# Weight loads of a two-layer gated cross-attention kernel go out turn by turn, and its opening is reordered

### Which function is being tuned?

```python
def layer(x, ctx, l):
    q = layernorm(x) @ Wq[l]                     # 8 x 112 x 256, 16 heads of 16
    k, v = kv_in(ctx, l) @ Wk[l], kv_in(ctx, l) @ Wv[l]   # kv_in: layer 0 normalises ctx, layer 1 does not
    p = softmax(masked(q @ k.T / 4))             # 8 x 16 x 112 x 375
    x = x + tanh(g_xattn[l]) * ((p @ v) @ Wo[l] + bo[l])
    z = quant(layernorm(x))                      # int8 (l = 0) or fp4 blocks of 16 (l = 1)
    h = quant(silu(z @ quant(Wg[l]).T) * (z @ quant(Wu[l]).T))   # 256 -> 704
    return x + tanh(g_ffn[l]) * (h @ quant(Wd[l]).T)

x = layer(layer(x, ctx, 0), ctx, 1)
```

### What does the change do?

All weight transfers leave the opening. `BULK` names what goes out at the end of each turn 0 to 5, behind that turn's last small transfer. The context load of a turn comes behind its placements, and three rows of bias (`ob`) with the last constant rows go out in turn 0. The projection bias and batch 2's context moments move on VectorE from the opening into turn 0 (`B`, `CM`); batch 0's values are multiplied behind batch 1's first products; the transposed context of batch 0 lies in `w4[0]`. The second context and layer 0's output weights change places in the queue, some small loads move to ScalarE's queue, and `w_raw`'s first half is split in two transfers. The int8 pieces become three in each of turns 1 to 6.

```diff
 ORDER = (
-    ("... PV4 PV5 M1 "
-     "S10 T8 T9 S11 PV6 PV7 M2 S12 I T10 T11 S13 PV8 PV9 S14 PV10 PV11 E S15 X0 X1 D C QX W1 W2 J A G Q K0 OUT"),
+    ("... PV4 PV5 M1 I0 "
+     "S10 T8 T9 S11 PV6 PV7 M2 I1 S12 T10 T11 S13 PV8 PV9 I2 S14 PV10 PV11 E S15 X0 X1 D C QX W1 W2 A G Q K0 OUT"),
...
-FIRST = "X0 X1 K0 K1 kh QX km Q qh qm R1 V0 V1 V2"
-SECOND = "XR X0 X1 QX Q K0"
+FIRST = "X0 X1 K0 K1 kh QX km Q qh qm R1"
+SECOND = "X0 X1 QX Q XR K0"
+FIRST_VALUES = "V0 V1 V2"
+FIRST_TURN = "qh S0 S1 K1 qm S2 V0 S3 kh V1 S4 V2 N0 B S5 km S6 S7 S8 CM S9 S10 R S11 S12 N1 S13 M0 S14 M1 S15 M2 X0 X1 C QX A Q K0"
...
-INT8_FIRST = 6
+INT8_EACH = 3
+BULK = {0: ("wT1_0",), 1: ("w4_0", "wT1_1"), 2: ("w4_1",), 3: ("w4_2", "wT1_2"), 4: ("w_q1", "w_k1", "w_v1"), 5: ("w_o1",)}
...
             def turn_transfers(l, turn):
                 s = attn[l]
-                if turn + 3 < NB:
-                    if l == 0:
-                        sp.wait_ge(s["k32_ready"], (turn + 1) * HALF)
-                    else:
-                        sp.wait_ge(s["v_mm"], (turn + 1) * KC)
+                if l and turn + 3 < NB:
+                    sp.wait_ge(s["v_mm"], (turn + 1) * KC)
                     load_context(l, turn + 3)
                 if turn + 1 < NB:
                     store_queries(s, turn + 1)
                     store_keys(s, turn + 1)
                     place_queries(s, turn + 1)
                     if l == 0:
+                        if turn == 1:
+                            sp.wait_ge(const_rows[0], 16 * (2 * NBUF + 3))
                         place_fill(s, turn + 1)
                     place_keys(s, turn + 1)
+                    if l == 0 and turn + 3 < NB:
+                        sp.wait_ge(s["k32_ready"], (turn + 2) * HALF)
+                        load_context(l, turn + 3)
+                    if l == 0 and turn == 0:
+                        sp.wait_ge(prologue_done, 1)
+                        for part in range(3):
+                            sp.dma_start(ob[part:part + 1, :, :], ob_parts[:, part]).then_inc(const_rows[0], 16)
+                        constant_rows(0, 2)
...
+            def bulk_load(name):
+                kind, n = name[:-1], int(name[-1])
+                if kind == "wT1_":
+                    if n:
+                        sp.wait_ge(wT1_loaded, 16 * n)
+                    sp.dma_start(wT1[n][:, :], a[f"ffn0_{n}"]).then_inc(wT1_loaded, 16)
...
+            load_keep(0, 1)
             sp.dma_start(w_raw[:, :, 2 * D:4 * D], a["w_attn0"][:, :, 2 * D:4 * D]).then_inc(rest_loaded, 16)
...
             place_queries(s, 0)
-            for n in range(3):
-                sp.dma_start(wT1[n][:, :], a[f"ffn0_{n}"]).then_inc(ffn_w_loaded[0], 16)
...
-            for n in range(3):
-                sp.dma_start(w4[n][:, :], a[f"ffn1_{n}"]).then_inc(ffn_w_loaded[1], 16)
...
+            sp.dma_start(craw[2][0:KP, :], a["ctx_n"][2]).then_inc(craw_loaded[2], 16)
+            load_keep(0, 2)
+            sp.wait_ge(projection_loaded, 32)
+            sp.dma_start(w_o[0][:, :, :], a["w_attn0"][:, :, 3 * D:4 * D]).then_inc(projection_loaded, 16)
             for turn in range(NB):
                 turn_transfers(0, turn)
+                for name in BULK.get(turn, ()):
+                    bulk_load(name)
...
                     query_mask()
                     gate_factors()
-                    projection_bias()
-                    dve.wait_ge(w0_scaled, 2 * 3)
-                    dve.tensor_copy(gm[0:1, 13:14], graw[0:1, 0:1]).then_inc(prologue_done, 1)
                     keys(0, 0, 1)
```

More of the change, by code:

```diff
@@ L83 @@
 LN_EXP_SET, SILU_SET = 6, 18
-LAG = {"T": -1, "PV": -1, "E": -1, "D": -1, "G": -1, "OUT": -1, "S": 0, "A": 0, "W": 0, "I": 0, "TV": 0, "TS": 0, "WT": 0, "C": 3, "R": 2, "R1": 1, "XR": 0,
+LAG = {"T": -1, "PV": -1, "E": -1, "D": -1, "G": -1, "OUT": -1, "S": 0, "A": 0, "W": 0, "I": 0, "TV": 0, "TS": 0, "WT": 0, "C": 3, "R": 2, "R1": 1, "XR": 0, "B": 0, "CM": 2, "I": 0,
        "K1": 1, "V": 1, "kh": 1, "km": 1, "qh": 1, "qm": 1, "N": 2, "M": 2, "X": 2, "QX": 2, "Q": 2, "K0": 2,
@@ L113, in turn_items @@
         names = DRAIN[l]
+    elif l == 0 and turn == 0:
+        names = FIRST_TURN
     elif l == 0 and turn == NB - 1:
@@ L118, in turn_items @@
     for name in names.split():
[L119 to L123, removed]
+        kind, k, n = item(name, turn)
+        if kind == "I":
+            if turn < NB - 1:
+                yield kind, (turn - 1) * INT8_EACH + k, 0
             continue
-        kind, k, n = item(name, turn)
         if kind == "W" and not 2 <= turn < NB:
@@ L235, in build_program @@
         ctxT0 = take(128, [HALF, SK])
+        first_ctxT = w4[0][:, 0:HALF * SK].rearrange("p (f n) -> p f n", f=HALF)
         xT = take(128, [HALF, SQ])
@@ L307, in build_program @@
         craw_loaded, w_raw_loaded = [sem(f"craw_loaded{i}") for i in range(NBUF)], sem("w_raw_loaded")
-        tokens_and_projection_loaded = sem("tokens_and_projection_loaded")
+        projection_loaded = sem("projection_loaded")
         masks_loaded, w1_loaded = sem("masks_loaded"), sem("w1_loaded")
-        ffn_w_loaded = [sem(f"ffn_w_loaded{l}") for l in range(2)]
+        wT1_loaded, w4_loaded = sem("wT1_loaded"), sem("w4_loaded")
+        w_raw_q_loaded = sem("w_raw_q_loaded")
         ident_ready, mask_rows_ready, mask_rows_stored = sem("ident_ready"), sem("mask_rows_ready"), sem("mask_rows_stored")
@@ L317, in build_program @@
         wT_mm, wT_ready = [sem(f"wT_mm{l}") for l in range(2)], [sem(f"wT_ready{l}") for l in range(2)]
-        one_row, one_stored, ones_beside_v = sem("one_row"), sem("one_stored"), [sem(f"ones_beside_v{l}") for l in range(2)]
+        one_row, ones_beside_v = sem("one_row"), [sem(f"ones_beside_v{l}") for l in range(2)]
         w4_scaled, w4_abs, w4_const_ready = sem("w4_scaled"), sem("w4_abs"), sem("w4_const_ready")
@@ L345, in _ @@
         def _(sp):
+            sp.dma_start(craw[0][0:KP, :], a["ctx_n"][0]).then_inc(craw_loaded[0], 16)
             for t, n in ((m_int, "mask0"), (m_bytes, "mask1")):
                 sp.dma_start(t, a[n]).then_inc(masks_loaded, 16)
-            sp.dma_start(craw[0][0:KP, :], a["ctx_n"][0]).then_inc(craw_loaded[0], 16)
-            for t, n in ((graw[:, :], "scal"), (vecs, "vecs")):
-                sp.dma_start(t, a[n]).then_inc(small_loaded, 16)
             sp.dma_start(x[:, 0:2, :], a["x"][:, 0:2, :]).then_inc(x_loaded, 16)
+            for l in range(2):
+                sp.dma_start(ob_row[:, l, :], a[f"w_o{l}"][HD:HD + 1, 0, :]).then_inc(projection_loaded, 16)
             sp.wait_ge(one_row, 2)
-            sp.dma_start(one_scr[0], m_one).then_inc(one_stored, 16)
-            sp.dma_start(one_scr[1], m_zero).then_inc(one_stored, 16)
+            sp.dma_start(one_scr[0], m_one).then_inc(mask_rows_stored, 16)
+            sp.dma_start(one_scr[1], m_zero).then_inc(mask_rows_stored, 16)
             def load_keep(l, n):
@@ L439, in turn_transfers @@
                                  nmT[part * H:(part + 1) * H, :]).then_inc(s["nmx_loaded"], 16)
+            def bulk_load(name):
[4 more added lines that the diff above has]
+                    sp.dma_start(wT1[n][:, :], a[f"ffn0_{n}"]).then_inc(wT1_loaded, 16)
+                elif kind == "w4_":
+                    if n:
+                        sp.wait_ge(w4_loaded, 16 * n)
+                    sp.dma_start(w4[n][:, :], a[f"ffn1_{n}"]).then_inc(w4_loaded, 16)
+                elif kind == "w_o":
+                    for j in range(GROUP):
+                        for g in range(2):
+                            sp.dma_start(w_o[1][64 * g + HD * j:64 * g + HD * (j + 1), :, :],
+                                         a["w_o1"][32 * j:32 * j + HD].rearrange("d (f g) n -> d f g n", g=2)[:, :, g, :]
+                                         ).then_inc(w1_loaded, 16)
+                else:
+                    t = {"w_q": w_q, "w_k": w_k, "w_v": w_v}[kind][n]
+                    sp.dma_start(t[:, :, :], a[name]).then_inc(w1_loaded, 16)
             s = attn[0]
@@ L445, in _ @@
             sp.dma_start(fill_scr, m_rows[:, 2:5, :]).then_inc(mask_rows_stored, 16)
-            sp.wait_ge(mask_rows_stored, 32)
+            sp.wait_ge(mask_rows_stored, 64)
             load_keep(0, 0)
-            sp.wait_ge(one_stored, 32)
             for i in range(2):
                 constant_rows(0, i)
+            sp.dma_start(craw[1][0:KP, :], a["ctx_n"][1]).then_inc(craw_loaded[1], 16)
+            load_keep(0, 1)
             sp.dma_start(w_raw[:, :, 2 * D:4 * D], a["w_attn0"][:, :, 2 * D:4 * D]).then_inc(rest_loaded, 16)
[L452 to L460, removed]
+            sp.dma_start(x[:, 2:NB, :], a["x"][:, 2:NB, :]).then_inc(x_loaded, 16)
+            sp.dma_start(mqk_bytes, a["maskqk"]).then_inc(masks_loaded, 16)
             sp.wait_ge(const_rows[0], 64)
@@ L573, in _ @@
                     split(s, 0, q32, qparts, qr, "qh_ready", "qr_ready", "qm_ready", "ql_ready", "q_stored")
```

(66 more changed lines are left out.)

### Where does the old version spend its time?

The page is one execution under the profiler, slowest core; times in us unless marked ns, Lnnn a source line. Parts: engine busy times, 40 slices in busy tenths (PEclk is TensorE's granted clock), DMA queues, the critical chain, the costliest instruction groups (busy, mean ns, idle before and its releaser), DMA issues.

```text
span 603.6 us, 10735 instructions
## 1 busy us (share of the span) xinstructions
PE 487.9 (81%) x4003; PEld 329.3 (55%) x4003; DVE 386.1 (64%) x1196; ACT 251.3 (42%) x552; POOL 133.6 (22%) x147
## 2 busy tenths in 40 slices
PE   5658369999999888656657799999999985798984
PEld 2435246766666565434534567667667563465662
DVE  4357547988886753869956356556555546688972
ACT  3323126854865534336413335445445343122220
POOL 2212011365375434100022202202202000112120
PEclk8787569999999969859877799999999998989997
DMA  4877847546625630400036365474264100000000
GB/s 111 186 170 282 208 92 155 138 105 137 145 60 118 146 87 14 110 1 1 0 91 135 73 144 123 99 158 111 66 126 109 33 2 1 0 8 17 8 16 16
DMA packets 42343, 54.37 MB, mean 90 GB/s; under 512 B 19068, under 2 KB 35260, under 8 KB 40718
## 3 DMA queue, kind: packets, MB, share of 16 engines
q1 hardware_dynamic: 42018, 53.15, 38.1%
q10 hardware_dynamic: 272, 0.52, 0.3%
HBM read 40.53 MB, written 12.95 MB: 89 GB/s over the span
## 4 chain that ended last, share of the span: by engine, by line
PE 34%; issue 20%; DVE 16%; ACT 3%; POOL 1%; DMA 0%; POOLq 0%; SPq 0%; ACTq 0%; DVEq 0%
PE psum L1381 5%; PE psum L1626 4%; PE psum L1448 3%; PE psum L1435 3%; PE psum L1643 3%; PE psum L1417 3%; DVE arena L1010 2%; PE psum L1364 2%; PE psum L1481 2%; PE psum L1398 2%; PE psum L1314 1%; DVE arena L984 1%; DVE arena L1006 1%; PE psum L1634 1%; PE psum L1431 1%
## 5 line engine op out<-in xcount | busy, mean ns | idle before, releaser
L739 ACT ACTIVATE arena<-psum 125x448 f32<-125x448 f32 x192 | 94.0, 543 | 51.3 <-PE psum L1435 50.2
L1417 PE MATMUL psum<-arena 99*112 99x375 bf16 (+1 forms) x256 | 88.0, 359 | 32.1 <-issue 21.4
L1010 DVE CUSTOM_DVE_ANT_0 arena<-psum,maskqk 112x375 bf16<-112x375 f32 x128 | 68.4, 546 | 45.0 <-issue 43.7
L1006 DVE TENSOR_REDUCE arena<-psum 112x1 f32<-112x375 f32 x128 | 66.1, 543 | 34.2 <-PE psum L1417 31.7
L524 POOL TENSOR_TENSOR arena<-arena 128x750 f32<-128x750 f32 (+1 forms) x32 | 33.9, 1060 | 239.9 <-ACT arena L707 239.9
L1435 PEld LDWEIGHTS psum<-arena 102*125 102x125 bf16 x768 | 67.9, 142 | 14.0 <-ACT arena L739 3.7
L1435 PE MATMUL psum<-arena 102*125 102x112 bf16 x768 | 71.9, 226 | 1.9 <-ACT arena L739 1.9
L1417 PEld LDWEIGHTS psum<-arena 99*112 99x112 bf16 (+1 forms) x256 | 34.0, 136 | 60.4 <-issue 36.6
L1448 PE MATMUL psum<-arena 125*32 125x112 f32 x1536 | 58.8, 273 | 0.0
L1381 PE MATMUL psum<-arena,w_k 128*128 128x375 f32 x128 | 54.4, 553 | 1.4 <-DVE arena L973 1.4
L1398 PE MATMUL psum<-w_v,arena 128*125 128x256 f32 x192 | 53.4, 404 | 1.2 <-ACT arena L698 1.2
(11 more groups left out here) (193 smaller groups left out, 744.3 us busy)
## 6 DMA issues: line engine op xcount, KB each, us to landing
k_scr<-arena SPq DMA_DIRECT2D x48, 187.5 KB, 2.7
arena<-k_scr SPq DMA_DIRECT2D x16, 562.5 KB, 6.3
arena<-k_scr SPq DMA_DIRECT2D x16, 375.0 KB, 7.8
arena<-in_ctx_n SPq DMA_DIRECT2D x8, 375.0 KB
arena<-k_scr SPq DMA_DIRECT2D x16, 187.5 KB, 8.7
arena<-in_ctx_T SPq DMA_DIRECT2D x8, 375.0 KB, 4.0
q_scr<-arena SPq DMA_DIRECT2D x48, 56.0 KB, 2.8
arena<-q_scr SPq DMA_DIRECT2D x16, 168.0 KB, 3.1
```

Source lines behind the costliest of these rows:

```text
L739: act.activation(pr[k % NP], t_bank[k % 2][0:KP, 0:GROUP * SQ], ACT.Exp).then_inc(s["p_ready"], 1)
L1006: dve.tensor_reduce(nmax[:, k:k + 1], s_bank[at_bank][0:SQ, 0:SK], AX.X, ALU.max, negate=True).then_inc(s["nmax_ready"], 1)
L1010: dve.tensor_tensor_reduce(masked[at_bank], s_bank[at_bank][0:SQ, 0:SK], maskqk[:, :], 1.0, -2 * INF, ALU.add, ALU.max, accum_out=nmax[:, ...
L1417: pe.matmul(s_bank[at % NS][0:SQ, 0:SK], qx[i][0:rows, k, :], kx[i][0:rows, k, :], start=True, stop=True).then_inc(s["s_mm"], 1)
```

### How long did it take before?

| | |
|---|---|
| median of three runs | 600.57 us |
| the profiled execution | 605.35 us, span 603.6 us |
| busy TensorE, VectorE, ScalarE, GpSimd | 487.9, 386.1, 251.3, 133.6 us |
| TensorE and VectorE busy, 60 to 80 us | 5.92 and 8.94 us, granted clock 0.50, DMA share 0.88 |
| TensorE and VectorE busy, 160 to 180 us | 19.12 and 16.86 us, granted clock 1.00, DMA share 0.47 |
| bias arithmetic on VectorE (L916 to L921), before the first scores | 38.37 to 41.57 us |
| row-maximum transfers of turns 1 to 4 issued | 99.23, 120.64, 142.31, 164.62 us |

### What did the forecast say?

The prediction took TensorE as hardly resting in layer 0 except in two long waits for keys and queries from scratch memory. Its sum was 600.6 - 15 - 4 + 2, about 583 us, between 576 and 591.

### Did it help?

The edit cost 3.7% of the run time.

The changed kernel takes 624.67 us (median of four runs, 622.12 to 630.03) against 602.56 us for the kernel before on the same chip: a ratio of 1.037, interval 1.032 to 1.042. It is slower by 22 us.

The account below looks back on a forecast made before the run.

Parts of the forecast that it names:

- The strongest way to the other side: Layer 0's turns: six bulk loads each slow the next stores and placements over 3 us, eating 19 us; near 602, no own chance.
- The bulk's mechanism: Before the second turn's scores: key stores and placements wait behind bulk weights in the issuing queue; removing these gains 15 us.
- The second turn's start: Layer 0: split 10.5 us after first scores, about 10 us for store and placement; start after 20.5 us instead of 35.8.
- the 4 expected: Before the first turn's scores: 3.4 us of bias arithmetic and 631 KB leave; about 4 us of the 5.35 us wait back.
- The int8 pieces: Six pieces from the opening's wait go into later turns, 6.5 us of VectorE work; a third charged, 2 us.
- the 17 us forecast: Whole kernel: 15 us from the second turn's start and 4 us before the first turn, less 2 us for int8 pieces.

### Why was the prediction wrong?

The forecast was 583 us, and the kernel took 624.67 us.

**Main cause.** The context load of layer 0 was moved behind the key placements of its turn, and the forecast put no price on it: it took the turns behind the opening as unchanged but for the int8 pieces. With this load alone put back at the head of the turn the changed kernel took 593.06 us, 0.982 of the kernel before instead of 1.037; with this load alone moved in the kernel before, that one went from 605.49 to 644.81 us. The load is issued behind 1,125 KB of placements and reaches VectorE some 11 us later (11.8, 11.8, 11.1, 11.1 and 11.1 us in turns 0 to 4), while VectorE needs it 5 to 6 us sooner, at the turn's end. The keys and maxima of the next turn stand behind that operation in VectorE's program, so their split and placements, and with them the next context load, are late as well: turns of 29 us instead of 21.7. Four of them cost the 30.1 us that the changed kernel loses between turns 1 and 5; in 21.6 us of these TensorE stands, in 8.5 us it does the same work at a lower mean clock.

The Trainium skill, in "DMA: Bandwidth & Descriptors", section "Queues, rings and completion order", says that on each transfer engine the descriptors of a queue are consumed in ring order. The trace agrees: the three parts of a key placement land 6.4, 7.7 and 8.6 us after their issue (medians of the whole execution), and the load issued right behind them reached its reader after 11.1 to 11.8 us in every turn.

**The strongest way to the other side was named wrongly.** It was that bulk pieces slow the next turn's stores and placements. The delay of the context is the same behind 768 KB or 1,536 KB of bulk, and in the kernel before, with no bulk in its turns, the late context cost more: 32.8 us between turns 1 and 5. With the context at the head, turns last 23.4 us with the bulk in them and without it. The bulk is not the cause.

**The bulk's mechanism holds; that its price came close is partly luck.** 15 us were forecast for taking the weights out of the queue ahead of the second turn, all of it as an earlier start of that turn. With the context load at the head of the turn, bulk ahead of all turns took 607.36 us and bulk in the turns 593.06: 14.3 us. The reason given, transfers of the second turn behind the weights, shows as a wait of 10.68 us before the second turn's scores that vanishes. But the second turn itself starts only 11.3 us earlier; the rest was not in the forecast's account.

**The second turn's start was forecast too early.** 20.5 us after the first turn's scores were expected; the changed kernel shows 28.8 us, and with the context put back 26.2, against 35.8 before. With the context put back the data no longer decides: TensorE goes from the keys of batch 2 straight into the scores. The step counted the transfers and not turn 0's own work on TensorE, which lasted 21.3 us in the kernel before (44.88 to 66.15). To it come 5.47 us of TensorE's waiting (4.86 in the changed kernel) while VectorE does the bias arithmetic that the change moved into the turn, 49.18 to 53.74 us in the changed kernel. The forecast counted its leaving the opening as a gain and not its arrival in turn 0. The opening itself gave back 2.5 us of the 4 expected.

**The int8 pieces were undersized.** 2 us were charged for all; the turns with the context put back last 23.4 us against 21.6, 8.6 us over five turns, also when the bulk is not in the turns. TensorE's new waits there are for VectorE's split maximum (5.2 us in all, 1.8 at most, five times) and for the maxima (2.9 us). With two of the three pieces moved to the turn's end both waits are gone and most turns came down to 21.7 to 22.8 us, so the place between the maxima makes them. What the count costs by itself stays open: two turns of that kernel grew to over 25 us, and it took 600.42 us.

**Not forecast at all:** turn 7 lasts 17.3 us instead of 23.5, at a mean granted clock of 0.90 instead of 0.71. Without these 6 us the loss would be larger. It also flatters what is left of the forecast: with the context put back the change gained 12.4 of the 17 us forecast, and turn 7 gave 5.7 us of that. In the three kernels with no int8 piece at the end of turn 6 the turn lasts 17.2 to 17.9 us, in the three with one or two there 23.2 to 25.2 us; that the piece is the cause was not tested alone.

### What carries over to other kernels?

When a change reorders one queue, list every transfer in it and, for each, who needs it and when; a load with a whole turn of slack turns critical when it is put behind the turn's large transfers, and it feeds back when the next large transfers depend on its reader. Work that is moved has two prices, what leaves and what it meets at the new place: the next engine's program order and the other engines busy there. A large change that loses is best taken apart by its smallest piece, in both directions: put back alone in the new kernel, and done alone in the old one.

### What did the runs show of the hardware?

With two int8 pieces at the turn's end, VectorE's scalings of 128x256 took 0.87 us for three between the maxima and 3.64 us for three beside GpSimd's 128x768 operations. The Trainium skill's page "SBUF — State Buffer", section "SBUF: two separate sides", tells of a port pair that GpSimd and certain VectorE operations take exclusively, one waiting for the whole instruction of the other. The lengths agree with it; that this is the cause no run here separates.

Turn 7's length went with TensorE's granted clock, with the same matmuls each time (178 or 179 records): 23.53 us at a mean of 0.71 in the kernel before, 17.30 at 0.90 in the changed one, 17.86 at 0.83 with the context put back, 25.15 at 0.66 with int8 pieces at the turn's end. These means mix the two levels, 1.2 and 2.4 GHz; worked out from them, TensorE spent some 14, 3, 6 and 17 us of the turn at the lower one. In the two slow ones TensorE had stood for 2.07 and 3.06 us between turn 6's last work and the first scores; in the two quick ones no wait of that stretch was longer than 1.83 us. The windows of the kernel before and of the one with the context put back:

```profile
207.41:230.94 23.53, 20.00 (x179) 12.77 (x179) 13.17 (x32) 7.76 (x16) 7.79 (x8) 0.71 0.34 82
```

```profile
204.19:222.05 17.86, 16.81 (x178) 10.18 (x179) 11.99 (x30) 7.77 (x16) 7.14 (x8) 0.83 0.30 84
```
